# Moments of the splat stage's rows: made in the stage before, or in the splat stage itself

## The chip, the cores and the metric

One core of a Trainium2 chip runs the whole program. The metric is the device time of one execution in microseconds (us). TensorE (PE) multiplies matrices, VectorE (DVE), ScalarE (ACT) and GpSimd (POOL) work elementwise; each engine runs its own list of instructions in order, and they meet by semaphores. PEld is TensorE's loading of weights, DVEq and the like are an engine's queue: register work, branches and waits.

## The reference

The input is 32 samples of 256 tokens with 128 features. Six residual layers follow one another; each normalises its rows first (mean and variance over the 128 features). The change touches the first two:

```
x = x + 0.5 * _L0_ffn_ref(_layernorm(x), ...)    # zones: 3 of 8 experts a sample, 128 -> 512 -> 128
x = x + _L0_attn_ref(_layernorm(x), ...)         # splat attention, 16 heads, 16 splats
x = x + 0.5 * _L0_ffn_ref(_layernorm(x), ...)    # zones again
x = x + 0.5 * _L1_ffn_ref(_layernorm(x), ...)    # splines
x = x + _L1_attn_ref(_layernorm(x), ...)         # causal attention
x = x + 0.5 * _L1_ffn_ref(_layernorm(x), ...)    # splines

def _layernorm(x, axis=-1, eps=1e-05):
    m = jnp.mean(x, axis=axis, keepdims=True)
    v = jnp.var(x, axis=axis, keepdims=True)
    return (x - m) / jnp.sqrt(v + eps)
```

## The kernel before

All rows stay in SBUF in `x_res`: 128 partitions by 64 tiles of 128 features, two tiles a sample. The stages run one after the other, `start`, `route_a`, `zones_a`, `splat`, `route_b`, `zones_b`, `spline_a`, `causal`, `spline_b`; between stages the engines meet at a barrier, and some stages end with a clearing of semaphores (`recycle`). Within a stage each engine has a list written out by hand, with the first and last samples as static code and the middle ones in a loop whose sample number is in a register. `settle(engine, semaphore, value)` is a wait for such a value; it puts register work and two waits into the engine's queue.

A normalisation has four steps (class `RowNorm`): `statistics` on VectorE (two `bn_stats`, a wait, two `bn_aggr`, lines 117 to 128), `power` on GpSimd (variance + eps, then the power -1/2, lines 130 to 138), and an `apply`.

**Zone stage** (`zones`, line 735). TensorE's list for sample b is, for its three units k = 0, 1, 2: the first product of the unit after next (12 matmuls of 128x256, lines 804 to 806), the second product of unit k (12 matmuls, lines 818 to 820); behind k = 0 it turns the normalised rows of sample b + 2 (line 791), behind k = 1 it turns back the result of sample b - 1 (line 827). ScalarE takes the gelu of a first product (line 876). VectorE splits the gelu into a high and a low half in 16 bits (lines 922 and 925), and the second product waits for the low half. VectorE's list for sample b is: three splits, `keep_low` of sample b + 2 (line 915), `add` of sample b - 1 (line 932), which waits for the result turned back and puts it on `x_res`. GpSimd halves the normalised rows and adds them to `x_res` (`take_half`, lines 766 and 770). The normalisation of this stage uses moments that stand in `s.mean` and `s.rstd` since the stage before.

**Splat stage** (`splat_attention`, line 956). A slot is the work of one sample's attention together with pieces of its neighbours, 28 to 30 of them alike. TensorE's fills (line 1091) go to VectorE's maxima (line 1312), 16 in a slot. VectorE's list has `statistics(b + 4)` behind `share(b, 0)`, then the `ended.statistics(b - 2)` of rows that this stage has finished, then the maxima of the fourth fill. GpSimd squares, makes the power and applies it (`apply`, line 1376: `centered` line 1379, `normed` line 1384) for sample b + 3, and keeps the moments of the ended rows for the route and zones that follow.

Of the kernel before, what the change touches and what calls it, by code (L numbers as in the profile page):

```python
# [26 lines left out]
P = 128  # L27
SAMPLES = 32
# [706 lines left out]
def zones(nc, s, stage):  # L735

    with ExitStack() as ctx:
        sb, ps, sem = sb_maker(nc, ctx), ps_maker(nc, ctx), sem_maker(nc, ctx, stage)
        normed = [sb(f"{stage}_normed{i}", [P, TILES, P], F32) for i in range(2)]
# [19 lines left out]
        with nc.Block() as block:  # L759
            @block.gpsimd  # L760
            def _(pool):
                def take_half(b, parity):
                    rows = tile_of(s.x_res, b)
                    pool.wait_ge(norm_ready, b + 1)
                    wait(pool, x_ready, b)
                    nc.gpsimd.tensor_tensor(half[:, :, :], normed[parity][:, :, :],
                                            s.half[:, 0:1].unsqueeze(2).to_broadcast([P, TILES, P]),
                                            ALU.mult).then_inc(half_ready, 1)
                    settle(pool, half_ready, b + 1)
                    nc.gpsimd.tensor_tensor(rows, rows, half[:, :, :], ALU.add).then_inc(x_ready, 1)  # L770

                take_half(0, 0)
                take_half(1, 1)
                with pairs(pool, 2, SAMPLES) as i:
                    for parity in range(2):
                        take_half(i + parity, parity)

# [134 lines left out]
            def _(dve):  # L912
# [23 lines left out]
                def sample(b, parity, is_first=False, turns=True):  # L936
                    for k in range(TOP_K):
                        split_unit(TOP_K * b + k, b, k)
                    if turns:
                        keep_low(b + 2, parity)  # L940
                    if not is_first:
                        add(b - 1, 1 - parity)

# [3 lines left out]
                with pairs(dve, 1, LOOP_END) as i:  # L947
                    sample(i, 1)
                    sample(i + 1, 0)
# [3 lines left out]
                add(SAMPLES - 1, 1)  # L953


def splat_attention(nc, s, stage):
# [11 lines left out]
    with ExitStack() as ctx:  # L968
        sb, ps, sem = sb_maker(nc, ctx), ps_maker(nc, ctx), sem_maker(nc, ctx, stage)
        norm = RowNorm(nc, s, ctx, stage, 1, DEEP)  # L970
        ended = RowNorm(nc, s, ctx, stage + "_ended", 0, DEEP)
        normed, norm_ready = norm.out[0], norm.ready
# [58 lines left out]
        with nc.Block() as block:  # L1031
# [262 lines left out]
            def _(dve):  # L1294
                def statistics(b, at):

                    wait(dve, norm_ready, b - DEEP + 1)
                    norm.statistics(dve, b, at)

# [37 lines left out]
                def slot(b, at):  # L1337
# [24 lines left out]
                    if there(b, 4):  # L1362
                        statistics(b + 4, after)
# [11 lines left out]
            def _(pool):  # L1375
                def apply(b, at):
                    pool.wait_ge(norm.rstd_ready, b + 1)
                    wait(pool, norm_ready, b)
                    nc.gpsimd.tensor_tensor(centered[:, :, :], tile_of(s.x_res, b),
                                            norm.moments[at][:, :, 0:1].to_broadcast([P, TILES, P]),  # L1380
                                            ALU.subtract).then_inc(centered_ready, 1)
                    pool.wait_ge(centered_ready, b + 1)
                    wait(pool, normt_done, b)
                    nc.gpsimd.tensor_tensor(normed[:, :, :], centered[:, :, :],
                                            norm.rstd[at][:, :].unsqueeze(2).to_broadcast([P, TILES, P]),
                                            ALU.mult).then_inc(norm_ready, 1)
# [392 lines left out]
def build(nc, a, out):  # L1779
    with ExitStack() as ctx:  # L1780
# [50 lines left out]
        zones(nc, s, "zones_a")  # L1831
# [72 lines left out]
```

## Time and profile before

| | us |
|---|---|
| median of 3 runs | 1563.82 (1562.21 to 1566.64) |
| profiled execution | 1563.83 |
| its span, first to last instruction | 1562.0 |
| PE busy | 1433.0 (92%) |
| DVE busy | 1202.8 (77%) |
| ACT busy | 986.4 (63%) |
| POOL busy | 465.3 (30%) |
| DVE `splat_stats`, 64 bn_stats | 15.5, 0.284 each |
| DVE `splat_moments`, 64 bn_aggr | 8.1, 0.166 each |
| POOL `splat_shifted` and `splat_rstd`, 32 each | 6.3 and 22.3 |

A busy share is a mean over stages with different limits, so the stages are read one by one. In an order of time each line has the start in us from the span's start, the duration in us, the engine, the line of the kernel, the operation with what it writes and reads, how many instructions are merged into the line, and in brackets the engine's idle time before it with what ended it.

### The profile page before, as it was taken

What the parts mean: (1) busy time and instruction counts of PE and PEld (TensorE: products, weight loads), DVE (VectorE), ACT (ScalarE), POOL (GpSimd) and SP (SyncE); (2) the same over time, 40 slices, a digit from 0 to 9 for tenths busy, and PEclk for the clock granted to TensorE, in tenths of its full rate; (3) what the DMA queues carried; (4) which work ended last, traced back from release to release, by engine and by line L of the source; (5) the groups of instructions that cost most, each with busy time, mean ns of one, the idle gap of its engine ahead of it and who ended that gap; (6) DMA issues with size and microseconds to landing.
All of it is one profiled execution on the core that took longest, in us unless ns stands there. A gap on an engine that the chain in (4) does not pass through costs nothing. (4 is left out here: it accounts for less than half of the span.)

```text
span 1562.0 us, 43828 instructions
## 1 busy us (share of the span) xinstructions
PE 1433.0 (92%) x14442; PEld 1040.8 (67%) x14443; DVE 1202.8 (77%) x2634; ACT 986.4 (63%) x1478; POOL 465.3 (30%) x694
## 2 busy tenths in 40 slices
PE   1699999978999999999999987999999799799697
PEld 1499999955666666666666655999999544699443
DVE  8688888847778887877887854888888697587695
ACT  5366566534666666666666654665665399577597
POOL 6321221211222222222222202211221298222585
PEclk9999999988999999999999998999999899899899
DMA  5000000000000000000000000000000000000011
GB/s 237 1 1 0 0 0 0 0 1 1 2 2 2 1 0 0 0 0 0 0 0 1 2 2 2 1 0 0 0 0 0 1 0 1 1 0 1 8 47 54
DMA packets 9527, 14.40 MB, mean 9 GB/s; under 512 B 368, under 2 KB 8560, under 8 KB 8688
## 3 DMA queue, kind: packets, MB, share of 16 engines
q1 hardware_dynamic: 9456, 13.44, 2.3%
q8 instruction: 46, 0.75, 0.2%
q14 instruction: 25, 0.20, 0.0%
HBM read 9.25 MB, written 4.19 MB: 9 GB/s over the span
## 5 line engine op out<-in xcount | busy, mean ns | idle before, releaser
L1312 DVE TENSOR_REDUCE neg_max<-splat_fill_ps 128x2 f16<-128x512 f32 x512 | 334.0, 691 | 91.0 <-PE splat_fill_ps L1091 87.0
L1237 ACT ACTIVATE splat_probs<-splat_ring 128x1024 f32<-128x1024 f32 x256 | 248.1, 1021 | 98.3 <-PE splat_ring L1118 98.3
L876 ACT ACTIVATE zones_b_hidden<-zones_b_hidden_ps,gelu_scale 128x1024 f32<-128x1024 f32 x96 | 107.1, 1115 | 85.5 <-PE zones_b_hidden_ps L806 84.2
L876 ACT ACTIVATE zones_a_hidden<-zones_a_hidden_ps,gelu_scale 128x1024 f32<-128x1024 f32 x96 | 107.1, 1115 | 84.8 <-PE zones_a_hidden_ps L806 83.5
L1118 PE MATMUL splat_ring<-splat_queries,splat_keys 32*128 32x256 f32 x2048 | 153.0, 393 | 4.2 <-ACT splat_probs L1237 3.2
L1091 PE MATMUL splat_fill_ps<-splat_keys,splat_queries 32*128 32x256 bf16 x1024 | 146.0, 278 | 6.2 <-DVE neg_max L1312 3.3
L1132 PE MATMUL splat_mixed_ps<-splat_probs,values 128*32 128x256 f32 x2048 | 137.0, 385 | 0.4 <-ACT splat_probs L1237 0.4
L925 DVE SCALAR_TENSOR_TENSOR zones_b_hid_lo<-zones_b_hidden,unit_scale,zones_b_hid_hi 128x1024 f16<-128x1024 f32 x96 | 123.6, 1288 | 3.4
L925 DVE SCALAR_TENSOR_TENSOR zones_a_hid_lo<-zones_a_hidden,unit_scale,zones_a_hid_hi 128x1024 f16<-128x1024 f32 x96 | 123.6, 1288 | 3.4
L133 POOL TENSOR_TENSOR splat_ended_shifted<-splat_ended_moments,eps 128x2 f32<-128x2 f32 x32 | 6.3, 197 | 344.4 <-DVE splat_ended_moments L127 344.4
L1118 PEld LDWEIGHTS splat_ring<-splat_queries,splat_keys 32*128 32x128 f32 x2048 | 100.0, 185 | 11.6 <-ACT splat_probs L1237 4.4
L804 PE MATMUL zones_b_hidden_ps<-zones_b_norm_hi,wa_hi 128*128 128x256 f16 x384 | 105.8, 276 | 0.3 <-DVE zones_b_norm_lo L915 0.3
L804 PE MATMUL zones_a_hidden_ps<-zones_a_norm_hi,wa_hi 128*128 128x256 f16 x384 | 105.5, 275 | 0.3 <-DVE zones_a_norm_lo L915 0.3
L805 PE MATMUL zones_b_hidden_ps<-zones_b_norm_lo,wa_hi 128*128 128x256 f16 x384 | 105.8, 275 | 0.0
L806 PE MATMUL zones_b_hidden_ps<-zones_b_norm_hi,wa_lo 128*128 128x256 f16 x384 | 105.7, 275 | 0.0
L818 PE MATMUL zones_a_result_ps<-zones_a_hid_hi,wb_hi 128*128 128x256 f16 x384 | 104.7, 273 | 1.0 <-DVE zones_a_hid_lo L925 1.0
L805 PE MATMUL zones_a_hidden_ps<-zones_a_norm_lo,wa_hi 128*128 128x256 f16 x384 | 105.4, 275 | 0.0
L806 PE MATMUL zones_a_hidden_ps<-zones_a_norm_hi,wa_lo 128*128 128x256 f16 x384 | 105.4, 275 | 0.0
L818 PE MATMUL zones_b_result_ps<-zones_b_hid_hi,wb_hi 128*128 128x256 f16 x384 | 104.7, 273 | 0.6 <-DVE zones_b_hid_lo L925 0.6
L819 PE MATMUL zones_a_result_ps<-zones_a_hid_lo,wb_hi 128*128 128x256 f16 x384 | 104.7, 273 | 0.0
L820 PE MATMUL zones_a_result_ps<-zones_a_hid_hi,wb_lo 128*128 128x256 f16 x384 | 104.7, 273 | 0.0
L819 PE MATMUL zones_b_result_ps<-zones_b_hid_lo,wb_hi 128*128 128x256 f16 x384 | 104.7, 273 | 0.0
(356 smaller groups left out, 3498.3 us busy)
## 6 DMA issues: line engine op xcount, KB each, us to landing
x_res<-rows SPq DMA_DIRECT2D x4, 1024.0 KB, 18.8
out<-x_res SPq DMA_DIRECT2D x16, 256.0 KB, 2.3
stage_a<-wa SPq DMA_DIRECT2D x1, 2048.0 KB, 8.8
stage_b<-wb SPq DMA_DIRECT2D x1, 2048.0 KB, 13.2
packed<-table SPq DMA_DIRECT2D x1, 840.0 KB, 4.4
```

What stands on the lines that cost most here:

```text
L804: nc.tensor.matmul(out, s.wa_hi[:, at], x_hi, start=True, stop=False)
L805: nc.tensor.matmul(out, s.wa_hi[:, at], x_lo, start=False, stop=False)
L806: last = nc.tensor.matmul(out, s.wa_lo[:, at], x_hi, start=False, stop=True)
L818: nc.tensor.matmul(out, s.wb_hi[:, at], hi, start=(k == 0 and c == 0), stop=False)
L819: nc.tensor.matmul(out, s.wb_hi[:, at], lo, start=False, stop=False)
L876: nc.scalar.activation(hidden[k][:, :, :], hidden_ps[of][:, :, :], ACT.Gelu_apprx_tanh, scale=s.gelu_scale[:, :]).then_inc(gelu_done, 1)
L925: nc.vector.scalar_tensor_tensor(hid_lo[k][:, :, :], hidden[k][:, :, :], scale, hid_hi[k][:, :, :], ALU.mult, ALU.subtract).then_inc(split, 1)
L1091: last = nc.tensor.matmul(fill_ps[f % 2][:, n, :], upper(queries[at], rows, t + n, slice(tile * P, (tile + 1) * P)), upper(keys[at], rows, ...
L1118: last = nc.tensor.matmul(ring[g // 2][:, 2 * (g % 2) + key_tile, :], keys[at][rows, t, key_tile * P:(key_tile + 1) * P], queries[at][rows ...
L1132: last = nc.tensor.matmul(mixed_ps[head_rows(g), t % 2, :], s.values[:, at, key_tile, HEAD_GROUPS * t + g, :], probs[(2 * t + g // 2) % PR ...
L1237: nc.scalar.activation(probs[u % PROB_BUFFERS][:, :, :, :].rearrange("p h k i -> p (h k) i"), ring[u % 2][:, :, :], ACT.Exp).then_inc(exp_ ...
L1312: nc.vector.tensor_reduce(s.neg_max[:, tile, t:t + 2, GROUP * g + SPLATS], fill_ps[f % 2][:, :, :], AX.X, ALU.max, negate=True).then_inc(m ...
```

## The change

The first zone stage gets a second `RowNorm`, `ended`. Behind each `add` VectorE waits for that addition and for GpSimd's keeping two samples back, and makes the statistics of the rows it has just finished. GpSimd, four samples behind its `take_half`, adds eps, takes the power and copies mean and 1/std into `s.mean` and `s.rstd`. The splat stage loses `norm`, its own statistics and power, and its `apply` reads `s.mean` and `s.rstd`. VectorE's loop in both zone stages begins at sample 3, with samples 1 and 2 as static code, and GpSimd's at sample 6. The second zone stage has none of the added work.

```diff
-def zones(nc, s, stage):
+def zones(nc, s, stage, moments=False):
...
+        ended = RowNorm(nc, s, ctx, stage + "_ended", 0)
...
+                def keep_moments(b, parity):
+                    ended.power(pool, b, parity)
+                    columns = slice(TILES * b, TILES * (b + 1)) if isinstance(b, int) else bass.ds(b * TILES, TILES)
+                    settle(pool, ended.rstd_ready, b + 1)
+                    nc.gpsimd.tensor_copy(s.mean[:, columns], ended.moments[parity][:, :, 0])
+                    nc.gpsimd.tensor_copy(s.rstd[:, columns], ended.rstd[parity][:, :]).then_inc(ended.ready, 1)
...
-                with pairs(pool, 2, SAMPLES) as i:
+                with pairs(pool, 6, SAMPLES) as i:
                     for parity in range(2):
                         take_half(i + parity, parity)
+                        if moments:
+                            keep_moments(i + parity - 4, parity)
+                if moments:
+                    for b in range(SAMPLES - 4, SAMPLES):
+                        keep_moments(b, b % 2)
...
                     if not is_first:
                         add(b - 1, 1 - parity)
+                        if moments:
+                            end(b - 1, 1 - parity)
+
+                def end(b, parity):
+                    settle(dve, added, b + 1)
+                    settle(dve, ended.ready, b - 1)
+                    ended.statistics(dve, b, parity)
...
-                with pairs(dve, 1, LOOP_END) as i:
+                sample(1, 1)
+                sample(2, 0)
+                with pairs(dve, 3, LOOP_END) as i:
                     sample(i, 1)
                     sample(i + 1, 0)
...
                 add(SAMPLES - 1, 1)
+                if moments:
+                    end(SAMPLES - 1, 1)
...
-        norm = RowNorm(nc, s, ctx, stage, 1, DEEP)
...
-                    if there(b, 4):
-                        statistics(b + 4, after)
...
-                def apply(b, at):
-                    pool.wait_ge(norm.rstd_ready, b + 1)
-                    wait(pool, norm_ready, b)
+                def apply(b):
+                    columns = slice(TILES * b, TILES * (b + 1)) if isinstance(b, int) else bass.ds(b * TILES, TILES)
+                    settle(pool, norm_ready, b)
                     nc.gpsimd.tensor_tensor(centered[:, :, :], tile_of(s.x_res, b),
-                                            norm.moments[at][:, :, 0:1].to_broadcast([P, TILES, P]),
+                                            s.mean[:, columns].unsqueeze(2).to_broadcast([P, TILES, P]),
...
                     if there(b, 3):
-                        norm.power(pool, b + 3, at)
-                        apply(b + 3, at)
+                        apply(b + 3)
...
-        zones(nc, s, "zones_a")
+        zones(nc, s, "zones_a", moments=True)
```

## Rows read from the trace of the kernel before

**Rows 1.** Busy time by stretch: first zone stage, splat stage; columns engines, clock, DMA.
```profile
83.60:291.10 207.50, 207.50 (x1903) 187.11 (x1902) 169.94 (x201) 126.70 (x175) 41.56 (x51) 1.00 0.00 0
404.62:872.79 468.17, 466.49 (x6037) 286.74 (x6033) 374.63 (x829) 311.84 (x391) 114.25 (x255) 1.00 0.00 1
```

**Rows 2.** Order of time, VectorE, first zone stage, two samples' ends.
```profile
291.05 0.42 DVE L932 TENSOR_TENSOR x_res<-x_res,zones_a_result_ps 128x256 f32 x1 [0.83 <-PE zones_a_result_ps L827]
291.64 0.75 DVE L922 TENSOR_SCALAR zones_a_hid_hi<-zones_a_hidden,unit_scale 128x1024 f16<-128x1024 f32 x1 [0.18 <-issue]
292.43 1.28 DVE L925 SCALAR_TENSOR_TENSOR zones_a_hid_lo<-zones_a_hidden,unit_scale,zones_a_hid_hi 128x1024 f16<-128x1024 f32 x1
...
299.36 0.42 DVE L932 TENSOR_TENSOR x_res<-x_res,zones_a_result_ps 128x256 f32 x1 [0.84 <-PE zones_a_result_ps L827]
299.70 0.75 DVE L922 TENSOR_SCALAR zones_a_hid_hi<-zones_a_hidden,unit_scale 128x1024 f16<-128x1024 f32 x1
300.48 1.28 DVE L925 SCALAR_TENSOR_TENSOR zones_a_hid_lo<-zones_a_hidden,unit_scale,zones_a_hid_hi 128x1024 f16<-128x1024 f32 x1
```

**Rows 3.** Order of time, TensorE, the second products that read those halves.
```profile
294.65 0.27 PE L818 MATMUL zones_a_result_ps<-zones_a_hid_hi,wb_hi 128*128 128x256 f16 x1
...
302.94 0.27 PE L818 MATMUL zones_a_result_ps<-zones_a_hid_hi,wb_hi 128*128 128x256 f16 x1
```

**Rows 4.** Order of time, VectorE and TensorE, last sample of the first zone stage.
```profile
329.75 1.28 DVE L925 SCALAR_TENSOR_TENSOR zones_a_hid_lo<-zones_a_hidden,unit_scale,zones_a_hid_hi 128x1024 f16<-128x1024 f32 x1
...
331.17 0.27 PE L818 MATMUL zones_a_result_ps<-zones_a_hid_hi,wb_hi 128*128 128x256 f16 x1 [0.55 <-DVE zones_a_hid_lo L925]
```

**Rows 5.** Order of time, VectorE, statistics of a splat slot in the loop.
```profile
602.24 0.49 DVE L120 BATCH_NORM_STATS2 splat_stats<-x_res 128x6 f32 x2
602.83 0.25 DVE L127 BATCH_NORM_AGGREGATE splat_moments<-splat_stats 128x2 f32<-128x6 f32 x2
603.14 0.49 DVE L120 BATCH_NORM_STATS2 splat_ended_stats<-x_res 128x6 f32 x2
...
603.89 1.26 DVE L1312 TENSOR_REDUCE neg_max<-splat_fill_ps 128x2 f16<-128x512 f32 x2
606.68 0.70 DVE L1312 TENSOR_REDUCE neg_max<-splat_fill_ps 128x2 f16<-128x512 f32 x1 [1.53 <-PE splat_fill_ps L1091]
```

**Rows 6.** Order of time, one TensorE step of three splat slots; VectorE's last slot alike.
```profile
867.63 0.40 PE L1101 MATMUL splat_misc_ps<-ident,neg_max 128*128 128x128 f16 x4
...
885.55 0.40 PE L1101 MATMUL splat_misc_ps<-ident,neg_max 128*128 128x128 f16 x4
...
890.33 0.47 DVE L120 BATCH_NORM_STATS2 splat_ended_stats<-x_res 128x6 f32<-128x128 f32 x2
...
903.48 0.40 PE L1101 MATMUL splat_misc_ps<-ident,neg_max 128*128 128x128 f16 x4
```

**Rows 7.** Order of time, VectorE and GpSimd at the change of stage; a copy later.
```profile
333.68 0.42 DVE L932 TENSOR_TENSOR x_res<-x_res,zones_a_result_ps 128x256 f32<-128x256 f32 x1 [2.31 <-PE zones_a_result_ps L827]
335.23 0.49 DVE L120 BATCH_NORM_STATS2 splat_stats<-x_res 128x6 f32<-128x128 f32 x2 [1.13 <-PEq L253]
336.76 0.71 POOL L137 TENSOR_TENSOR splat_rstd<-splat_shifted,minus_half 128x2 f32<-128x2 f32 x1
337.55 0.61 POOL L1379 TENSOR_TENSOR splat_centered<-x_res,splat_moments 128x256 f32<-128x256 f32 x1
...
944.82 0.19 POOL L1391 COPY mean<-splat_ended_moments 128x2 f32<-128x2 f32 x1
```

**Rows 8.** Order of time, GpSimd and VectorE at once: two places.
```profile
75.35 1.24 POOL L770 TENSOR_TENSOR x_res<-x_res,zones_a_half 128x256 f32 x1 [0.26 <-POOL zones_a_half L766]
76.05 1.63 DVE L925 SCALAR_TENSOR_TENSOR zones_a_hid_lo<-zones_a_hidden,unit_scale,zones_a_hid_hi 128x1024 f16<-128x1024 f32 x1
...
1251.88 1.29 POOL L199 TENSOR_TENSOR spline_a_rstd<-spline_a_shifted,minus_half 128x4 f32<-128x4 f32 x1
1252.58 0.55 DVE L1477 TENSOR_SCALAR spline_a_bent<-spline_a_inner_b,packed,minus_bias 128x512 f32<-128x512 f32 x1
```

More of the change, by code:

```diff
@@ L770, in take_half @@
                     nc.gpsimd.tensor_tensor(rows, rows, half[:, :, :], ALU.add).then_inc(x_ready, 1)
-                take_half(0, 0)
-                take_half(1, 1)
-                with pairs(pool, 2, SAMPLES) as i:
+                def keep_moments(b, parity):
[4 more added lines that the diff above has]
+                    nc.gpsimd.tensor_copy(s.rstd[:, columns], ended.rstd[parity][:, :]).then_inc(ended.ready, 1)
+                for b in range(4):
+                    take_half(b, b % 2)
+                take_half(4, 0)
+                if moments:
+                    keep_moments(0, 0)
+                take_half(5, 1)
+                if moments:
+                    keep_moments(1, 1)
+                with pairs(pool, 6, SAMPLES) as i:
                     for parity in range(2):
                         take_half(i + parity, parity)
+                        if moments:
[3 more added lines that the diff above has]
+                        keep_moments(b, b % 2)
             @block.tensor
@@ L942, in sample @@
                         add(b - 1, 1 - parity)
+                        if moments:
+                            end(b - 1, 1 - parity)
[3 more added lines that the diff above has]
+                    ended.statistics(dve, b, parity)
                 keep_low(0, 0)
@@ L953, in _ @@
                 add(SAMPLES - 1, 1)
+                if moments:
+                    end(SAMPLES - 1, 1)
 def splat_attention(nc, s, stage):
@@ L969, in splat_attention @@
         sb, ps, sem = sb_maker(nc, ctx), ps_maker(nc, ctx), sem_maker(nc, ctx, stage)
-        norm = RowNorm(nc, s, ctx, stage, 1, DEEP)
         ended = RowNorm(nc, s, ctx, stage + "_ended", 0, DEEP)
-        normed, norm_ready = norm.out[0], norm.ready
+        normed, norm_ready = sb(stage + "_normed", [P, TILES, P], F32), sem("norm_ready")
         centered = sb(stage + "_centered", [P, TILES, P], F32)
@@ L1294, in _ @@
             def _(dve):
-                def statistics(b, at):
-                    wait(dve, norm_ready, b - DEEP + 1)
-                    norm.statistics(dve, b, at)
                 def keep_values(b, at):
@@ L1375, in _ @@
             def _(pool):
-                def apply(b, at):
-                    pool.wait_ge(norm.rstd_ready, b + 1)
-                    wait(pool, norm_ready, b)
+                def apply(b):
+                    columns = slice(TILES * b, TILES * (b + 1)) if isinstance(b, int) else bass.ds(b * TILES, TILES)
+                    settle(pool, norm_ready, b)
                     nc.gpsimd.tensor_tensor(centered[:, :, :], tile_of(s.x_res, b),
-                                            norm.moments[at][:, :, 0:1].to_broadcast([P, TILES, P]),
+                                            s.mean[:, columns].unsqueeze(2).to_broadcast([P, TILES, P]),
                                             ALU.subtract).then_inc(centered_ready, 1)
-                    pool.wait_ge(centered_ready, b + 1)
-                    wait(pool, normt_done, b)
+                    settle(pool, centered_ready, b + 1)
+                    settle(pool, normt_done, b)
                     nc.gpsimd.tensor_tensor(normed[:, :, :], centered[:, :, :],
-                                            norm.rstd[at][:, :].unsqueeze(2).to_broadcast([P, TILES, P]),
+                                            s.rstd[:, columns].unsqueeze(2).to_broadcast([P, TILES, P]),
                                             ALU.mult).then_inc(norm_ready, 1)
```

## Prediction

> **What bounds the kernel now.** I read three views, in this order. First the busy time in stretches, to find the bound of the two stages that the change touches [rows 1]. In the steady part of the first zone stage TensorE is busy for all of 207.50 us, VectorE for 169.94, GpSimd for 41.56; in the steady part of the splat stage TensorE has 466.49 of 468.17 us, VectorE 374.63, GpSimd 114.25. So TensorE sets the pace in both, and what the other engines do counts only where TensorE ends up waiting for it. The second view is VectorE's own order of time at a sample's end in the zone stage, laid beside TensorE's [rows 2, 3]; it tells how late VectorE may be. The third is VectorE's order of time round the statistics in a splat slot, and one slot that has fewer of them [rows 5, 6].
>
> **What is taken from the splat stage** is, in each of 28 slots with statistics for a later sample, two bn_stats and two bn_aggr on VectorE, and the addition of eps and the power on GpSimd; four further samples are normalised while the stage fills. On VectorE a set costs 0.90 us from its start to that of the next instruction (602.24 to 603.14), 0.75 where static code follows (603.14 to 603.89) [rows 5]. None of it is on TensorE's path, for two reasons. Right behind the statistics VectorE takes two maxima and then waits 1.53 us for TensorE's next fill [rows 5]: a shorter turn makes that wait longer. And the trace holds the experiment already. Sample 32 doesn't exist, so the slot at 890.33 has the statistics of the ended rows alone, and that slot takes 903.48 - 885.55 = 17.93 us where the slot before took 885.55 - 867.63 = 17.92 [rows 6]. I take 0 for 28 slots; the bounds are 0.02 us either way in each, so 0.6 in all. GpSimd's power and addition go too, and the normalised rows come earlier in a slot; nobody waits for them.
>
> **What is added to the zone stage.** Each sample gets, behind VectorE's addition of the previous sample's result (line 932), a wait for that very addition, a wait on GpSimd that is two samples old and therefore free, two bn_stats and two bn_aggr. GpSimd gets an addition, a power and two copies, for which it has four fifths of its time free [rows 1]; they stand behind a wait for the statistics, and queued behind that is only the halving of a sample for which nobody is in a hurry.
>
> What is queued behind the added wait on VectorE is another matter: the split of the next sample's first unit (lines 922 and 925), and for that TensorE's second product waits. So the question is whether the added time S between addition and split fits into the cover that the split has.
>
> The cover: the low half starts at 300.48 and takes 1.28, so it is ready at 301.76, and TensorE begins the product at 302.94 [rows 2, 3]. Where TensorE really waits for a low half it begins 0.14 after it (329.75 + 1.28 = 331.03, then 331.17) [rows 4]. Cover: 302.94 - 301.76 - 0.14 = 1.04 us. Every other sample has the branch of VectorE's loop ahead of its split: 0.59 from addition to split (291.05 to 291.64) where the other has 0.34 (299.36 to 299.70) [rows 2]. There the low half ends at 292.43 + 1.28 = 293.71 and the product begins at 294.65: cover 0.80 us.
>
> S has three terms:
> (a) From the addition to the first bn_stats. Lower bound: 0.42 of addition and the 0.04 by which a dependent pair is apart (291.64 + 0.75 = 292.39, then 292.43) [rows 2]: 0.46. Upper bound: 0.42 and the whole 0.31 between bn_aggr and the next bn_stats in the splat slot, which has the same register work and waits in it (602.83 to 603.14) [rows 5]: 0.73. That gap counts from the first of two bn_aggr, so I take 0.42 + 0.04 + 0.20 = 0.66.
> (b) From bn_stats to bn_aggr: 0.59 (602.24 to 602.83) [rows 5].
> (c) From bn_aggr to the split. Without a branch at least 0.16 (0.75 - 0.59, static code behind it) [rows 5], at most 0.10 for the second bn_aggr and all of the 0.34 that now lies between addition and split [rows 2]: 0.44; I take 0.37, since the register work for the split stays. With the branch 0.59 to 0.69; I take 0.69, since it can only begin at the second bn_aggr.
> Off these go the 0.34 or 0.59 that are there already. S = 0.66 + 0.59 + 0.37 - 0.34 = 1.28 without a branch (0.87 to 1.42) and 0.66 + 0.59 + 0.69 - 0.59 = 1.35 with one (1.05 to 1.42).
>
> So TensorE waits 1.28 - 1.04 = 0.24 us (0 to 0.38) in one kind of sample and 1.35 - 0.80 = 0.55 (0.25 to 0.62) in the other. Such a wait isn't made up: the addition itself waits 0.83 us for TensorE to turn the previous result back [rows 2], so a late TensorE makes the next addition, and with it the next split, as late again, and each sample pays anew. VectorE itself still holds S: it is idle for (207.50 - 169.94) / 25 = 1.50 us in each of the 25 samples of that stretch [rows 1]. The new loop holds samples 3 to 28: 14 ends without a branch (the last one leaves the loop) and 12 with one. 14 x 0.24 + 12 x 0.55 = 10.0 us (12 x 0.25 = 3.0 to 14 x 0.38 + 12 x 0.62 = 12.8). The ends in samples 1, 2, 29 and 30 are static code, with S near 0.46 + 0.59 + 0.16 - 0.34 = 0.87: 0; that of sample 31 stands before an addition that waits 2.31 us for TensorE anyway [rows 7]: 0.
>
> Here a rule of the Trainium skill speaks for less. The rows say that an instruction which depends on the one before starts 0.04 us after its end, and an independent one 0.08 before it (299.36 + 0.42 = 299.78, then 299.70) [rows 2]. The Trainium skill (VectorE: DVE Perf Modes, The DRAIN you can't avoid) holds that a semaphore between two Vector instructions costs nothing extra. By that, term (a) would be 0.34, S 0.96 and 1.03, and the sum 12 x 0.23 = 2.8 us, which is rival 1 below. The trace disagrees by 0.12 us for the wait alone, without register work.
>
> **The change of stage.** Today the last addition (333.68 + 0.42 = 334.10) is followed by 1.13 us of barrier, and from the first statistics at 335.23 to the centring at 337.55 go 2.32 us [rows 7]. The same chain now stands ahead of the barrier: statistics at 334.14, 2.32 to the instruction behind the power, which is now the first of two copies of 0.19 [rows 7], the barrier of 1.13, then the centring at 337.97: +0.4 us (0 to 0.6). The second zone stage has its VectorE loop started two samples later and no added work: 0.
>
> **Sum.** The profiled execution took 1563.83 us, 1562.0 of them span; the median of three is 1563.82, so it stands for them. 1563.8 + 10.0 + 0.4 - 0 = 1574.2, say 1574 us (1566 to 1578 by the bounds of the terms).
>
> **Rivals.**
> 1. *The cover holds.* Were S 0.9 to 1.05, no sample or only those with the branch would wait, by up to 0.25 us: 1563.8 + 0 to 3.0 + 0.4 = 1564 to 1567. For it: all of S over 1.05 is register work and waiting of VectorE's queue, which I took from a slot of another stage. Against it: terms (b) and the addition alone are 1.01 of it.
> 2. *GpSimd's new work holds up the split.* Its four instructions fall just into the first split. A GpSimd addition of 128x256 has stretched a low half from 1.28 to 1.63 us (75.35 against 76.05) [rows 8]. Against it: a power of two columns a tile, begun at 1251.88, did not hold up the split-like instruction at 1252.58, which kept its 0.55; the power was the one that got longer, 1.29 [rows 8]. Small operands seem to hold little. At 0.2 us in each of 26 samples: 1579. The Trainium skill (SBUF — State Buffer, Who interferes with whom) calls the shared access an exclusive lock, kept for the whole instruction. If so here, the power's 0.71 us [rows 7] stands in the split: S + 0.7, 26 x 0.7 = 18 us more, 1592; I give that 0.03. The trace agrees for the addition and not for the power.
> 3. *Faster: VectorE's time in the splat stage was on the path after all.* It would be the maxima behind the statistics, for which a fill waits; then 28 x 0.75 = 21 us come back, and with the 10 lost 1553. It decides only from the point where the 1.53 us of waiting behind them is gone, and the slot at 890.33 speaks against it.
>
> **How the numbers follow.** Forecast, 1568.5 to 1582: 0.62. Rival 1: 0.24. Rival 2 beyond that: 0.08, with the 0.03 in it. Rival 3: 0.06. 0.3%, about what a measurement of this kernel tells from no change, is 4.7 us: slower 0.70, within 0.24, faster 0.06. The range of 8 in 10 runs from the cover holding, 1564, to the GpSimd rival at somewhat more than its 0.2 us a sample, 1584.
>
> **What would show it.** Right: in the first zone stage the second product of a sample's first unit waits for the low half, some 0.2 and 0.5 us in turn; the period of a sample, 8.31 us between two additions [rows 2], grows to 8.5 and 8.9; the static splat slot stays at 17.92 us, with VectorE idle longer ahead of its maxima. Wrong: no wait of TensorE for the low half in the loop (rival 1), low halves over 1.28 us (rival 2), static splat slots under 17.9 us (rival 3). What would most likely be off is the register work in terms (a) and (c).

## The result, and the profile after

| | before | after |
|---|---|---|
| median of the runs | 1563.01 us | 1576.55 us (1575.43 to 1577.88) |
| after / before, 95% interval | | 1.0084 (1.0068 to 1.0100) |
| profiled execution, its span | 1563.83, 1562.0 us | 1576.60, 1574.8 us |
| granted clock, mean | 0.977 | 0.976 |

The change costs 13.5 us. The forecast was 1574, slower. To find the 12.8 us by which the two spans differ, the execution is cut where TensorE begins something new; each start is the first or last that the view of a tile gives for TensorE.

| us | before | after |
|---|---|---|
| first zone stage: first product to last turned result | 268.7 | 282.1 |
| change of stage: to the splat stage's first turned row | 5.5 | 5.5 |
| its start-up: to its first mix | 39.6 | 41.1 |
| splat stage: first to last mix | 561.6 | 561.8 |
| all behind it | 621.9 | 619.7 |

All of the loss is in the first zone stage, 13.4 us. The other rows move by +1.5, +0.2 and -2.2. What lies behind the splat stage is the same code in all twelve kernels of this study and takes 619.7 to 622.9 there, so the -2.2 lies within what it moves by itself. The +1.5 goes with TensorE's granted clock, the last column but two in the rows of the start-up: a mean of 0.71 before and 0.61 after, between the levels 0.50 (1.2 GHz) and 1.00 (2.4 GHz).

```profile
338.90:378.50 39.60, 31.11 (x245) 17.85 (x245) 21.35 (x41) 11.87 (x15) 9.36 (x15) 0.71 0.00 1
352.20:393.30 41.10, 32.74 (x248) 18.59 (x250) 20.34 (x33) 11.98 (x15) 6.66 (x9) 0.61 0.00 1
```

In the twelve kernels, one profile each, start-ups at a mean clock of 0.69 to 0.71 take 38.8 to 39.7 us, at 0.65 or 0.66 they take 40.0 to 40.8, and at 0.61 they take 40.8 to 41.1. Four of the twelve have the splat stage of before, and they are found at 0.71, 0.66, 0.65 and 0.61. So the +1.5 can't be told from what the clock does without the change.

In the view of stretches (columns as in [rows 1]) TensorE is no longer busy throughout in the zone stage, and it is as busy as before in the splat stage. GpSimd's busy share of the zone stage rises from 0.20 to 0.62, by far more than the 23.5 us that leave the splat stage (114.25 to 90.76); the run without GpSimd below asks whether that matters.

```profile
85.00:325.00 240.00, 231.02 (x2077) 201.71 (x2075) 202.64 (x328) 138.15 (x192) 149.60 (x166) 1.00 0.00 0
418.80:887.00 468.20, 466.42 (x6036) 286.67 (x6032) 359.53 (x724) 311.79 (x391) 90.76 (x203) 1.00 0.00 1
```

Order of time on VectorE at two samples' ends, which answers to [rows 2]: the statistics and their aggregation stand between the addition and the split (now L943, L946).

```profile
294.40 0.42 DVE L953 TENSOR_TENSOR x_res<-x_res,zones_a_result_ps 128x256 f32 x1 [0.70 <-PE zones_a_result_ps L848]
295.11 0.49 DVE L120 BATCH_NORM_STATS2 zones_a_ended_stats<-x_res 128x6 f32 x2 [0.29 <-DVE x_res L953]
295.69 0.25 DVE L127 BATCH_NORM_AGGREGATE zones_a_ended_moments<-zones_a_ended_stats 128x2 f32<-128x6 f32 x2
296.04 0.75 DVE L943 TENSOR_SCALAR zones_a_hid_hi<-zones_a_hidden,unit_scale 128x1024 f16<-128x1024 f32 x1
296.83 1.28 DVE L946 SCALAR_TENSOR_TENSOR zones_a_hid_lo<-zones_a_hidden,unit_scale,zones_a_hid_hi 128x1024 f16<-128x1024 f32 x1
...
303.01 0.42 DVE L953 TENSOR_TENSOR x_res<-x_res,zones_a_result_ps 128x256 f32 x1 [0.59 <-PE zones_a_result_ps L848]
303.62 0.49 DVE L120 BATCH_NORM_STATS2 zones_a_ended_stats<-x_res 128x6 f32 x2 [0.19 <-DVE x_res L953]
304.22 0.25 DVE L127 BATCH_NORM_AGGREGATE zones_a_ended_moments<-zones_a_ended_stats 128x2 f32<-128x6 f32 x2
304.96 0.75 DVE L943 TENSOR_SCALAR zones_a_hid_hi<-zones_a_hidden,unit_scale 128x1024 f16<-128x1024 f32 x1 [0.50 <-issue]
305.75 1.28 DVE L946 SCALAR_TENSOR_TENSOR zones_a_hid_lo<-zones_a_hidden,unit_scale,zones_a_hid_hi 128x1024 f16<-128x1024 f32 x1
```

And TensorE, which answers to [rows 3]: there the product waited for nothing, here it waits in every sample, a short and a long wait in turn.

```profile
297.87 0.27 PE L827 MATMUL zones_a_hidden_ps<-zones_a_norm_hi,wa_lo 128*128 128x256 f16 x1
298.31 0.28 PE L839 MATMUL zones_a_result_ps<-zones_a_hid_hi,wb_hi 128*128 128x256 f16 x1 [0.17 <-DVE zones_a_hid_lo L946]
...
307.32 0.28 PE L839 MATMUL zones_a_result_ps<-zones_a_hid_hi,wb_hi 128*128 128x256 f16 x1 [0.54 <-DVE zones_a_hid_lo L946]
...
315.96 0.28 PE L839 MATMUL zones_a_result_ps<-zones_a_hid_hi,wb_hi 128*128 128x256 f16 x1 [0.17 <-DVE zones_a_hid_lo L946]
```

Read here the starts, not the waits in brackets. From product to product it is now 9.01 and 8.64 us, 17.65 a pair; two samples of before took 16.59 (two additions 8.31 and 8.28 apart). The loss is 1.06 us a pair, the bracketed waits only 0.71. The bracket counts from the end of the matmul before, which the profile models 0.27 long although the next normally starts 0.11 later; so each bracket hides some 0.16 more. The product at 298.31 starts 0.44 behind the matmul at 297.87, which is 0.33 more than usual, and the one at 307.32 is late by 0.70. Counted so, the stage has 13 short waits of 0.33, 12 long ones of 0.70 to 1.01 (8.75 in all), and 0.14 and 0.18 at the two ends of VectorE's loop: 13.4 us, all of the loss.

The splat stage, TensorE's step of [rows 6] in the last slots: 17.93 us a slot, as before. VectorE waits 1.97 us where it waited 1.53 in [rows 5], and 0.29 ahead of two maxima that had not waited: 0.73 us more, about what was taken away.

```profile
866.54 0.40 PE L1132 MATMUL splat_misc_ps<-ident,neg_max 128*128 128x128 f16 x4
...
884.47 0.40 PE L1132 MATMUL splat_misc_ps<-ident,neg_max 128*128 128x128 f16 x4
...
618.26 1.30 DVE L1338 TENSOR_REDUCE neg_max<-splat_fill_ps 128x2 f16<-128x512 f32 x2 [0.29 <-PE splat_fill_ps L1122]
621.53 1.89 DVE L1338 TENSOR_REDUCE neg_max<-splat_fill_ps 128x2 f16<-128x512 f32 x3 [1.97 <-PE splat_fill_ps L1122]
```

The change of stage, VectorE's last addition and GpSimd's first centring, which answers to [rows 7]: 3.91 us apart, before 337.55 - 333.68 = 3.87.

```profile
346.96 0.42 DVE L953 TENSOR_TENSOR x_res<-x_res,zones_a_result_ps 128x256 f32<-128x256 f32 x1 [1.36 <-PE zones_a_result_ps L848]
347.42 0.49 DVE L120 BATCH_NORM_STATS2 zones_a_ended_stats<-x_res 128x6 f32<-128x128 f32 x2
...
349.37 0.18 POOL L778 COPY mean<-zones_a_ended_moments 128x2 f32<-128x2 f32 x1
...
350.87 0.61 POOL L1403 TENSOR_TENSOR splat_centered<-x_res,mean 128x256 f32<-128x256 f32 x1 [1.19 <-SPq L1062]
```

### The profile page after: what moved, and what is told of

Same layout as the page of the kernel before. It is cut to its first block and busy times, and to the rows that moved or that the text cites. A ratio compares the mean times of both kernels' runs of the same rounds, so it can differ in the third digit from the quotient of the medians.

```text
span 1574.8 us, 43971 instructions
## 1 busy us (share of the span) xinstructions
PE 1437.4 (91%) x14442; PEld 1038.4 (66%) x14443; DVE 1204.9 (77%) x2634; ACT 985.6 (63%) x1478; POOL 552.1 (35%) x758
## 5 line engine op out<-in xcount | busy, mean ns | idle before, releaser
L946 DVE SCALAR_TENSOR_TENSOR zones_b_hid_lo<-zones_b_hidden,unit_scale,zones_b_hid_hi 128x1024 f16<-128x1024 f32 x96 | 123.6, 1288 | 3.4
L946 DVE SCALAR_TENSOR_TENSOR zones_a_hid_lo<-zones_a_hidden,unit_scale,zones_a_hid_hi 128x1024 f16<-128x1024 f32 x96 | 123.6, 1288 | 3.4
L841 PE MATMUL zones_b_result_ps<-zones_b_hid_hi,wb_lo 128*128 128x256 f16 x384 | 104.7, 273 | 0.0
## 6 DMA issues: line engine op xcount, KB each, us to landing
stage_b<-wb SPq DMA_DIRECT2D x1, 2048.0 KB, 13.4
```

Of the source, the lines that this page charges most:

```text
L841: last = nc.tensor.matmul(out, s.wb_lo[:, at], hi, start=False, stop=(k == TOP_K - 1 and c == CHUNKS - 1))
L946: nc.vector.scalar_tensor_tensor(hid_lo[k][:, :, :], hidden[k][:, :, :], scale, hid_hi[k][:, :, :], ALU.mult, ALU.subtract).then_inc(split, 1)
```

## The experiments

All times are medians, beside 1563.0 to 1563.9 for before on the same chips. The stages, in us of the profiled execution, are those of the table above.

| | median us | ratio to before (95%) | zone stage | change of stage | start-up |
|---|---|---|---|---|---|
| zone half alone | 1579.49 | 1.0103 (1.0086 to 1.0120) | 282.3 | 7.6 | 40.0 |
| splat half alone | 1561.20 | 0.9986 (0.9977 to 0.9996) | 268.6 | 3.2 | 40.0 |
| end two samples later | 1565.10 | 1.0014 (1.0005 to 1.0024) | 269.4 | 5.6 | 40.9 |
| VectorE's loop written out | 1564.02 | 1.0004 (0.9994 to 1.0013) | 268.7 | 5.6 | 40.8 |
| more statistics, in the loop | 1579.61 | 1.0101 (1.0084 to 1.0118) | 284.8 | 5.6 | 40.8 |
| zone half without GpSimd | 1577.47 | 1.0086 (1.0069 to 1.0103) | 282.3 | 6.1 | 40.8 |
| TensorE's loop written out | 1576.47 | 1.0082 (1.0065 to 1.0099) | 281.2 | 5.6 | 39.7 |
| both ends freed | 1559.52 | 0.9974 (0.9963 to 0.9986) | 269.0 | 1.9 | 38.8 |
| more statistics, written out | 1569.07 | 1.0031 (1.0020 to 1.0043) | 273.9 | 5.6 | 41.0 |
| waits only | 1563.74 | 1.0001 (0.9992 to 1.0011) | 268.5 | 5.3 | 40.8 |

**The two halves apart.** First the zone stage as changed, with the splat stage's function put back as it was before; then the reverse, for which one line does:

```diff
-        zones(nc, s, "zones_a", moments=True)
+        zones(nc, s, "zones_a")
```

> Only the zone stage's half of the change: each sample's moments are made and kept there, and the splat stage still makes its own statistics as before, so the work is done twice. Theory (TensorE waits for the late split in the zone stage, and taking the statistics out of the splat stage is worth 0): about 1576.5 us, the time of the whole change, within 2 us; the zone stage 13.3 us longer than before, TensorE's waits for the low half 0.17 and 0.54 us in turn as in the whole change. Rival (the removal in the splat stage did give something back, and the zone stage cost more than the sum shows): longer than the whole change by that gift; at 28 x 0.2 us it would be 1582. The other rival (the zone stage is not where the time went): near 1563.

> Only the splat stage's half: it centres and scales with what stands in the mean and rstd columns, and the zone stage makes no moments, so the rows of the splat stage are normalised with moments that are not theirs. Theory: 0 for the 28 slots with less work on VectorE, and some 2.3 us less at the change of stage, where the statistics and the power of the first sample (335.23 to 337.55 in the trace of before) are gone and nothing stands in their place: 1561 us (1559 to 1563). Rival (VectorE's time in the splat stage was on the path): 28 x 0.2 to 0.75 us less, 1540 to 1556, with the period of a splat slot under 17.9 us. Rival (the half of the change in the splat stage costs something by itself, about the 1.5 us by which the splat stage starts up more slowly in the whole change): 1564 or more.

The zone half has all of the zone stage's loss. Its time missed the expected 1576.5 by 3, because I forgot that statistics then stand on both sides of the barrier: the change of stage takes 7.6 us, 2.1 more than in the whole change. The splat half alone comes out as expected: 2.3 us at the change of stage, and nothing in the slots. There the same step stands 17.93 us apart, with VectorE relieved:

```profile
867.63 0.40 PE L1132 MATMUL splat_misc_ps<-ident,neg_max 128*128 128x128 f16 x4
...
885.56 0.40 PE L1132 MATMUL splat_misc_ps<-ident,neg_max 128*128 128x128 f16 x4
```

**The place.** The same instructions, two samples later and behind the second unit's split.

```diff
                     for k in range(TOP_K):
                         split_unit(TOP_K * b + k, b, k)
+                        if k == 1 and moments and not (isinstance(b, int) and b < 2):
+                            end(b - 2, parity)
...
                         add(b - 1, 1 - parity)
-                        if moments:
-                            end(b - 1, 1 - parity)
```

> The whole change, but in the zone stage the statistics of sample b stand two samples later behind the second unit's split, not right behind the addition and ahead of the first unit's split. The same instructions run on VectorE and GpSimd. In the trace of before VectorE waits 0.38 to 0.46 us for the third unit's gelu and 0.83 for the addition's input behind that place, and the third unit's low half has about 2 us of cover. Theory (only the place ahead of the first split costs, since its cover is about 1 us): TensorE waits for no low half, the zone stage is as long as before, 1564 us (1562 to 1566). Rival (it is the amount of work on VectorE or GpSimd's contention with it that costs, wherever it stands): 1570 or more, with TensorE's waits spread over other units.

The zone stage takes 269.4 us, and the profile prints no wait for a low half in the loop, with the same work on both engines. So it is the place, not the amount. This place has an interference of its own: the first split's low half takes 1.63 us, beside GpSimd's addition of the half that now falls on it. Without a branch the cover swallows that. With one, the split also starts later (0.72 us behind the addition for 0.59) and its high half takes 0.96 for 0.75, beside GpSimd's halving: 0.13 + 0.21 + 0.35 = 0.69 us against a cover of 0.65. The product then starts 0.29 behind the low half (293.25 + 1.63 = 294.88, then 295.17) and some 0.04 late, too little for a printed wait. Such delays, in every second sample, make up most of the 0.7 us over 268.7.

```profile
284.12 0.91 POOL L772 TENSOR_TENSOR x_res<-x_res,zones_a_half 128x256 f32 x1 [0.26 <-POOL zones_a_half L768]
...
284.48 1.63 DVE L946 SCALAR_TENSOR_TENSOR zones_a_hid_lo<-zones_a_hidden,unit_scale,zones_a_hid_hi 128x1024 f16<-128x1024 f32 x1
...
292.25 0.96 DVE L943 TENSOR_SCALAR zones_a_hid_hi<-zones_a_hidden,unit_scale 128x1024 f16<-128x1024 f32 x1 [0.30 <-issue]
293.25 1.63 DVE L946 SCALAR_TENSOR_TENSOR zones_a_hid_lo<-zones_a_hidden,unit_scale,zones_a_hid_hi 128x1024 f16<-128x1024 f32 x1
...
295.17 0.28 PE L839 MATMUL zones_a_result_ps<-zones_a_hid_hi,wb_hi 128*128 128x256 f16 x1
```

**The register work.** VectorE's loop in the first zone stage as static code, everything else as changed.

```diff
+                if moments:
+                    for i in range(3, LOOP_END, 2):
+                        sample(i, 1)
+                        sample(i + 1, 0)
...
                     with pairs(dve, 3, LOOP_END) as i:
```

> The whole change, but VectorE's loop over the samples of the first zone stage is written out, so that its waits and addresses are constants; TensorE, ScalarE and GpSimd keep their loops. In the whole change the time between addition and first split grew by 1.30 us without a branch (1.64 against 0.34) and by 1.36 with one (1.95 against 0.59). Theory (what goes beyond the instructions themselves is register work of the loop): 0.46 from addition to statistics, 0.59 to the aggregation, 0.16 to 0.35 to the split, less 0.34: 0.87 to 1.06, against a cover of about 1 us: TensorE waits 0 to 0.1 us a sample, 1564 to 1567 us. Rival (the waits of dependent instructions cost this much without any register): S stays near 1.25, a wait of 0.25 to 0.35 us in each of 30 samples: 1571 to 1574.

From addition to split it is 1.21 us in the rows below, so S = 1.21 - 0.34 = 0.87, and the zone stage is back at 268.7 with the same work at the same place.

```profile
290.80 0.42 DVE L953 TENSOR_TENSOR x_res<-x_res,zones_a_result_ps 128x256 f32<-128x256 f32 x1 [0.75 <-PE zones_a_result_ps L848]
291.25 0.49 DVE L120 BATCH_NORM_STATS2 zones_a_ended_stats<-x_res 128x6 f32<-128x128 f32 x2
...
292.01 0.72 DVE L943 TENSOR_SCALAR zones_a_hid_hi<-zones_a_hidden,unit_scale 128x1024 f16<-128x1024 f32 x1
```

**More work at that place, in the loop and in static code.** Two further bn_stats behind the aggregation.

```diff
                     ended.statistics(dve, b, parity)
+                    for t in range(TILES):
+                        nc.vector.bn_stats(again[:, t, :], tile_of(s.x_res, b, t))
```

> The whole change with two further bn_stats, of the same rows into a buffer that nobody reads, behind the bn_aggr of each sample in the first zone stage: 0.45 to 0.49 us more on VectorE ahead of the first split. Theory (the cover is used up, so that every further us ahead of the split is a us of TensorE, once a sample): 26 samples of the loop x 0.45 to 0.49, and in the four samples of static code 0.87 + 0.47 = 1.34 of delay against a cover of some 1 us, 0.3 each: 13 to 14 us over the whole change, 1589 to 1591. Rival (waits are made up in part, since VectorE still has idle time in each sample): 7 us over it or less, 1584 or less.

A miss: 3 us over the whole change, not 13. The rival's price came, 7 us or less, but not by its mechanism: two additions are 8.98 and 8.79 us apart in turn to the end of the loop, so no wait is made up. In the loop 0.45 us of work moves the split by little:

```profile
287.17 0.42 DVE L954 TENSOR_TENSOR x_res<-x_res,zones_a_result_ps 128x256 f32 x1 [0.60 <-PE zones_a_result_ps L849]
...
289.07 0.75 DVE L944 TENSOR_SCALAR zones_a_hid_hi<-zones_a_hidden,unit_scale 128x1024 f16<-128x1024 f32 x1 [0.18 <-issue]
...
296.15 0.42 DVE L954 TENSOR_TENSOR x_res<-x_res,zones_a_result_ps 128x256 f32 x1 [0.70 <-PE zones_a_result_ps L849]
...
297.99 0.74 DVE L944 TENSOR_SCALAR zones_a_hid_hi<-zones_a_hidden,unit_scale 128x1024 f16<-128x1024 f32 x1
```

With the branch 1.90 us lie between (1.95 without the further work), without it 1.84 (1.64). Ahead of the split with the branch the "issue" gap shrank from 0.50 to 0.18. My reading is that the gap is VectorE's queue preparing the split, and that this runs while the engine works, so that the further work fell into time that was lost already. If so, static code must show the full price.

> The whole change with VectorE's zone loop written out (by itself 1564.0 us, 0.87 us added between addition and split, none of it felt) and with the two further bn_stats of the earlier experiment, which in the loop cost only 0.20 us in one kind of sample and -0.05 in the other. Theory (in the loop the further work hid behind register work of VectorE's queue, which takes its time whether the engine works or not; in static code nothing hides it): 0.37 to 0.45 us more between addition and split, so 1.24 to 1.32 against a cover of 0.97: TensorE waits 0.27 to 0.35 us in each of 30 samples, 8 to 10.5 us, 1572 to 1575. Rival (two bn_stats without anybody waiting for them cost 0.1 to 0.2 us anywhere): 0.97 to 1.07 in all, 0 to 0.1 us a sample, 1564 to 1567.

```profile
286.76 0.42 DVE L954 TENSOR_TENSOR x_res<-x_res,zones_a_result_ps 128x256 f32<-128x256 f32 x1 [0.56 <-PE zones_a_result_ps L849]
...
288.34 0.74 DVE L944 TENSOR_SCALAR zones_a_hid_hi<-zones_a_hidden,unit_scale 128x1024 f16<-128x1024 f32 x1
```

It does: 1.58 us, 0.37 more than 1.21, the lower end of what was expected. The time is 5 us over the written-out kernel, not 8 to 10.5: two additions are 8.41 and 8.50 us apart in turn, against 8.30, so 0.11 and 0.20 a sample. The price was right and the cover was larger than the 0.97 I used: 1.24 - 0.11 = 1.13 and 1.24 - 0.20 = 1.04. Without the loop's register work the addition itself starts earlier, 0.42 us after TensorE starts to turn the result back (290.38 to 290.80 in the written-out kernel) where before it took 0.56 (298.80 to 299.36 [rows 2]). That is 0.14 us of the 0.15 by which 1.13 exceeds the 0.98 that the loop of before has with a hand-over of 0.20 (worked out in the next section). The 0.09 between the two covers is TensorE's own branch, as the run on the hand-over shows.

```profile
298.80 0.38 PE L827 MATMUL zones_a_result_ps<-ident,zones_a_result 128*128 128x128 f32 x2
...
290.38 0.38 PE L848 MATMUL zones_a_result_ps<-ident,zones_a_result 128*128 128x128 f32 x2
```

The first of these rows is from before, the second from the written-out kernel.

**The waits alone.** The kernel before, with nothing added but the waits; the first of the two is for the very addition that precedes it, as in the change, and not for a count long reached, as my text has it.

```diff
                         add(b - 1, 1 - parity)
+                        if moments:
+                            settle(dve, added, b)
+                            settle(dve, high, b - 2)
```

> The kernel before, with nothing of the change but two waits against a register on VectorE behind each addition of the first zone stage, on counts that have been reached, and its loop started at sample 3 as in the change. It measures what waits and register work alone put between addition and split: 0.34 us in the kernel before without a branch and 0.59 with one; 1.64 and 1.95 in the whole change, where static code has 1.21. Theory (register work is 0.43 of the 1.30 added without a branch, and 0.49 with one): 0.2 to 0.45 us more between addition and split, under the cover, so 1563 to 1564 us and no wait of TensorE for a low half in the loop. Rival (waits that are long fulfilled cost nothing, and the loop's extra time comes from waiting for the addition itself): 0.34 and 0.59 stay as they are.

```profile
282.47 0.42 DVE L932 TENSOR_TENSOR x_res<-x_res,zones_a_result_ps 128x256 f32 x1 [0.84 <-PE zones_a_result_ps L827]
283.45 0.75 DVE L922 TENSOR_SCALAR zones_a_hid_hi<-zones_a_hidden,unit_scale 128x1024 f16<-128x1024 f32 x1 [0.56 <-DVE x_res L932]
...
290.75 0.42 DVE L932 TENSOR_TENSOR x_res<-x_res,zones_a_result_ps 128x256 f32 x1 [0.82 <-PE zones_a_result_ps L827]
291.83 0.76 DVE L922 TENSOR_SCALAR zones_a_hid_hi<-zones_a_hidden,unit_scale 128x1024 f16<-128x1024 f32 x1 [0.66 <-DVE x_res L932]
```

Without a single instruction of work the split moves from 0.34 to 0.98 us behind the addition, and from 0.59 to 1.08: waits and their registers put 0.64 and 0.49 us there, where the whole change puts 1.30 and 1.36. That is more than the 0.2 to 0.45 expected. The cover holds it, and the time stays.

**GpSimd.** The zone half without GpSimd's four instructions.

```diff
-                        if moments:
-                            keep_moments(i + parity - 4, parity)
...
-                    settle(dve, ended.ready, b - 1)
+                    settle(dve, high, b - 1)
```

> Only the zone stage's half of the change, and of that VectorE's part alone: GpSimd's addition, power and two copies of each sample are left out (the splat stage makes its own statistics as before, so the result is the reference's). VectorE's second wait stays, on a count that has long been reached. To be compared with the zone stage's half with GpSimd's work (1579.5 us). Theory (GpSimd's small instructions hold up nothing; low halves kept their 1.28 us beside them): a zone stage of 282 us as there, 1577 to 1580, the lower end if the last power and copies were on the path at the change of stage. Rival (GpSimd holds up the split or the statistics in some way the profile doesn't show): 26 x 0.1 to 0.3 us less, 1569 to 1576, with a zone stage of 274 to 279 us.

The zone stage keeps its 282.3 us. Of the 2.0 us between the medians 1.5 stand at the change of stage (6.1 against 7.6), where the last power and copies are gone. In the trace of the whole change all low halves but one have their 1.28 us; the one, of 1.63 at the stage's start, lies beside GpSimd's addition as in [rows 8]. It is GpSimd that waits, with a power of 1.81 us beside a split and of 0.70 at the end of the stage, where VectorE stands still. The long power, begun 0.18 us behind the low half of 296.83, ends 0.71 behind that half's end (298.82 and 298.11), as if it had begun only there. And where a power begins first, 0.50 us ahead of a low half, the low half still takes 1.28 us and the power 1.03:

```profile
297.01 1.81 POOL L137 TENSOR_TENSOR zones_a_ended_rstd<-zones_a_ended_shifted,minus_half 128x2 f32<-128x2 f32 x1 [0.16 <-POOL zones_a_ended_shifted L133]
...
322.46 1.03 POOL L137 TENSOR_TENSOR zones_a_ended_rstd<-zones_a_ended_shifted,minus_half 128x2 f32<-128x2 f32 x1
322.96 1.28 DVE L946 SCALAR_TENSOR_TENSOR zones_a_hid_lo<-zones_a_hidden,unit_scale,zones_a_hid_hi 128x1024 f16<-128x1024 f32 x1
...
348.61 0.70 POOL L137 TENSOR_TENSOR zones_a_ended_rstd<-zones_a_ended_shifted,minus_half 128x2 f32<-128x2 f32 x1
```

**The hand-over to TensorE.** TensorE's loop as static code, VectorE's kept.

```diff
+                if moments:
+                    for i in range(1, LOOP_END - 1, 2):
+                        sample(i, 1)
+                        sample(i + 1, 0)
...
                     with pairs(pe, 1, LOOP_END) as i:
```

> The whole change, but TensorE's loop over the samples of the first zone stage is written out; VectorE keeps its loop. From the end of the low half to the product that waits for it the static code of before took 0.14 us, the loop of the whole change 0.20 us (296.83 + 1.28 to 298.31) and 0.29 us (305.75 + 1.28 to 307.32) in turn. Theory (the difference is TensorE's register work behind its wait): 0.14 everywhere, so 13 x 0.06 + 13 x 0.15 = 2.7 us less in the zone stage, 279.4 us of it, and 1574 us. Rival (the hand-over has nothing to do with TensorE's loop): a zone stage of 282.1 us as in the whole change, 1576.5.

```profile
297.53 0.28 PE L839 MATMUL zones_a_result_ps<-zones_a_hid_hi,wb_hi 128*128 128x256 f16 x1 [0.17 <-DVE zones_a_hid_lo L951]
...
306.49 0.28 PE L839 MATMUL zones_a_result_ps<-zones_a_hid_hi,wb_hi 128*128 128x256 f16 x1 [0.45 <-DVE zones_a_hid_lo L951]
```

Half right: the longer wait falls from 0.54 to 0.45, and both products start 0.20 behind the low half (296.05 + 1.28 = 297.33, 305.01 + 1.28 = 306.29). So TensorE's own branch was 0.09 of the 0.29, and the zone stage is 0.9 us shorter, close to 12 x 0.09 = 1.1. Why it isn't 0.14 as in [rows 4] stays open. The medians don't tell the two kernels apart.

**A version that beats both.** VectorE's loop written out, the last sample's statistics behind the barrier, the first sample's rows centred and scaled ahead of it.

```diff
                 add(SAMPLES - 1, 1)
-                if moments:
-                    end(SAMPLES - 1, 1)
...
+                    pool.wait_ge(ended.ready, 1)
+                    nc.gpsimd.tensor_tensor(s.first_centered[:, :, :], tile_of(s.x_res, 0),
+                                            s.mean[:, 0:TILES].unsqueeze(2).to_broadcast([P, TILES, P]),
+                                            ALU.subtract).then_inc(first_ready, 1)
...
+                    rows = s.first_normed if is_first else normed
```

> A version that should beat both kernels: the whole change with VectorE's zone loop written out (1564.0 us by itself, with a change of stage of 5.6 us from the last turned result to the first turned row of the splat stage), and with nothing of the moments left at the change of stage: the last sample's statistics are made at the start of the splat stage, which needs them only 28 slots later, and GpSimd centres and scales the first sample's rows at the end of the zone stage. Theory (what stands between the last addition and the first turned row is on TensorE's path, whatever VectorE's load): 5.6 us becomes the barrier alone, some 1.7 to 2.0, so 3.6 to 3.9 us less than 1564.0: 1560 to 1561 us. Rival (another chain ends at the same time at the start of the splat stage, or the lower clock there gives it back): 1562 or more.

1559.52 us, 0.9974 of before. The first row is now turned 1.9 us after the last result, with the barrier alone between:

```profile
333.44 0.44 PE L857 MATMUL zones_a_result_ps<-ident,zones_a_result 128*128 128x128 f32 x2 [0.56 <-ACT zones_a_result L912]
335.52 0.41 PE L1085 MATMUL splat_misc_ps<-ident,first_normed 128*128 128x128 f32 x2 [1.64 <-PEq L253]
336.41 1.13 PE L1091 MATMUL splat_misc_ps<-splat_normed_t,wqk 128*128 128x256 f32 x4 [0.47 <-ACT splat_normed_t L1294]
```

The change of stage is 3.7 us shorter than in the written-out kernel, as expected; the medians differ by 4.5, where 3.6 to 3.9 were expected. The start-up is 2.0 us shorter as well. Its first projection takes 1.13 us where before took 2.08; the granted clock there is 1.00 (2.4 GHz), and was 0.50 (1.2 GHz) in before, after 1.64 us in which TensorE stood idle and not 5.27:

```profile
338.91 0.69 PE L1038 MATMUL splat_misc_ps<-ident,splat_normed 128*128 128x128 f32 x2 [5.27 <-POOL splat_normed L1384]
340.07 2.08 PE L1044 MATMUL splat_misc_ps<-splat_normed_t,wqk 128*128 128x256 f32 x4 [0.47 <-ACT splat_normed_t L1247]
```

Over the whole start-up the mean clock is 0.69, against 0.61 in the written-out kernel. Two kernels that don't shorten the idle time have 0.71 there, so it is not shown that the 2.0 us come from this version's edit.

## Why the prediction was right, step by step

**Splat stage, 0**: right. The slot is 17.93 us with and without the statistics, and VectorE's waits grew by 0.73, about what was taken away. The slot that [rows 6] offered as an experiment had told it. Rival 3 falls.

**S**: right to 0.02 us. Predicted 1.28 and 1.35; measured 1.64 - 0.34 = 1.30 and 1.95 - 0.59 = 1.36. Of the terms (a) was 0.71 and 0.61 for 0.66, (b) 0.58 and 0.60 for 0.59, (c) 0.35 and 0.74 for 0.37 and 0.69. The static value, 0.87, was met exactly by the written-out loop. But I read the terms as durations that add up, and the further bn_stats show that in a loop they are not, which fits a queue and an engine that run side by side, so that the later one counts.

**The cover** is the term that was mis-sized: 1.04 and 0.80 predicted. I took the 0.14 us of hand-over from one place at the end of the stage [rows 4]; in the loop it is 298.31 - 298.11 = 0.20 and, with TensorE's branch, 307.32 - 307.03 = 0.29. That leaves 0.98 and 0.65, so waits of 0.32 and 0.71 in place of 0.24 and 0.55: 14 x 0.32 + 12 x 0.71 = 13.0 us where I had 10.0, a little over the upper bound that the terms gave. Measured by starts they are 0.33 and 0.70, and the stage's 13.4 us differ from 13.0 by single samples: one long wait of 1.01, 0.18 and not 0.32 where the loop is left, and 0.14 behind the static sample 2, where I had 0. That the bracketed waits were nearly those announced, 0.2 and 0.5, is chance: the brackets leave 0.16 out. And that the total missed by 2.4 us and not by 3.0 is chance too, since start-up and later stages moved by -0.5 together.

**Waits aren't made up**: right. 294.40 to 303.01 is 8.61 us between two additions, the next are 9.03 apart, and so in turn to the end of the loop.

**Change of stage, +0.4**: oversized, 0.04 in the rows of addition and centring. From statistics to the instruction behind the power it is 349.37 - 347.42 = 1.95 us in static code behind the zone stage, not the 2.32 of [rows 7].

**Rival 1** had the right lever, the register work: once VectorE's was gone, S was 0.87 and the cover held. Its price was too low, since the cover was smaller: an S of 0.9 to 1.05 leaves up to 0.07 us of waiting against 0.98, and 0.25 to 0.40 against 0.65. On its rule from the Trainium skill (VectorE: DVE Perf Modes, The DRAIN you can't avoid), that a semaphore between two Vector instructions costs nothing extra: the trace disagrees. Addition to statistics takes 0.45 with a constant to wait for, 0.61 to 0.71 with a register; an independent instruction starts 0.34 behind the addition.

**Rival 2** falls by the run without GpSimd. The exclusive lock of the Trainium skill (SBUF — State Buffer, Who interferes with whom) shows for the small instructions on GpSimd's side only, as the power of 1.81 us, and even where the power began first, at 322.46, the low half kept its 1.28. VectorE lost time to GpSimd only beside instructions of 128x256: once in every kernel at the stage's start [rows 8], in nearly every sample of the version with the later place, and once in the version that beats both.

## What to carry to other kernels

Before work is moved to an engine that has idle time, find the place in its order of time and the cover of what stands next in that queue; 1.50 us of idle time a sample was no help to a split with 0.65 of cover, while the same work in a place with more cover cost 0.7 us in the whole stage. In a loop, count waits against registers as work (0.5 to 0.6 us here for two of them behind an addition), and try constants before moving the work. Take the hand-over between engines from the loop itself, and the loss from starts, not from the waits that the profile prints.

## What the runs showed of the hardware

- 0.45 us of further work on VectorE moved the next instruction by -0.05 and 0.20 us in a loop, and by 0.37 in static code. This fits a queue that prepares the next instruction while the engine works.
- A wait on VectorE for its own last instruction delays the next by 0.64 us in the loop, with a second wait against a register beside it, where the order without them had 0.34 in all.
- The interference of GpSimd and VectorE went both ways: GpSimd's addition of 128x256, begun 0.36 us ahead of a low half, made that 1.63 us long for 1.28; a power of 2 columns, begun 0.18 us behind one, was itself 1.81 us long for 0.70, and one begun 0.50 us ahead left the low half at 1.28.
- From the end of a low half to the product that waits for it TensorE took 0.20 us, 0.29 with its own loop's branch ahead and 0.20 again with that loop written out; at one place at the end of the stage it was 0.14, which stays open.
